# Order of the gathered rows' copy and split, and banks and parts of the last block, in a mixture-of-experts kernel

**Profiler page.** One profiled execution on the slowest core, in us unless ns is written; L12 is line 12 of the kernel. 1 busy time (PEld: TensorE's weight loads), 2 busy tenths in 40 slices (PEclk: granted clock), 3 DMA queues, 4 the chain that ended last, 5 costly groups with the idle time before them and its releaser, 6 DMA issues.

```text
span 478.2 us, 10510 instructions
## 1 busy us (share of the span) xinstructions
PE 465.5 (97%) x3702; PEld 362.6 (76%) x3702; DVE 260.1 (54%) x577; ACT 267.9 (56%) x535; POOL 185.3 (39%) x257
## 2 busy tenths in 40 slices
PE   8998999998999999999999999999999999999996
PEld 5575775676666666678989989898998989886665
DVE  4989799975699987765232323324233232422242
ACT  2555434465568888875465555546555554645441
POOL 3260000588203877431443643554363444313000
PEclk9999999999999999999999999999999999999999
DMA  8914641044124896462131332323142232214411
GB/s 278 362 53 126 215 161 44 23 153 125 34 66 130 275 287 193 144 224 67 35 66 36 47 62 39 58 39 62 34 50 63 36 56 44 24 13 47 175 44 45
DMA packets 31360, 48.27 MB, mean 101 GB/s; under 512 B 4380, under 2 KB 16668, under 8 KB 31296
## 3 DMA queue, kind: packets, MB, share of 16 engines
q1 hardware_dynamic: 21552, 34.62, 22.1%
q0 software_dynamic: 9200, 12.57, 14.7%
q10 hardware_dynamic: 560, 0.41, 0.3%
HBM read 35.71 MB, written 12.93 MB: 102 GB/s over the span
## 4 chain that ended last, share of the span: by engine, by line
PE 73%; DVE 14%; POOL 5%; issue 2%; DMA 2%; ACT 2%; SPq 0%; DVEq 0%; ACTq 0%; POOLq 0%
PE ps L872 20%; PE ps L854 20%; PE ps L788 12%; PE ps L768 11%; PE ps L635 2%; DVE hs L1358 2%; PE ps L805 2%; POOL wr L477 2%; PE ps L602 1%; ACT hs L1031 1%; DVE wr L1212 1%; DVE xres L1329 1%; DMA xres<-in_x 1%; DVE xres L1502 1%; DVE rt L1525 1%
## 5 line engine op out<-in xcount | busy, mean ns | idle before, releaser
L1358 DVE SCALAR_TENSOR_TENSOR hs<-ps,hs 128x512 f16<-128x512 f32 (+1 forms) x156 | 100.0, 642 | 192.4 <-ACT hs L1031 192.4
L1028 ACT ACTIVATE ps<-ps 128x512 f32<-128x512 f32 (+1 forms) x156 | 85.1, 546 | 97.4 <-PE ps L768 52.9
L854 PE MATMUL ps<-rt,wr 128*128 128x256 f16 (+1 forms) x1104 | 117.3, 256 | 1.7 <-DVE rt L1525 1.3
L1031 ACT ACTIVATE hs<-ps 128x512 f16<-128x512 f32 (+1 forms) x156 | 87.1, 559 | 53.6 <-PE ps L872 47.7
L872 PE MATMUL ps<-wr,hs 128*128 x936 | 116.6, 273 | 0.0
L854 PEld LDWEIGHTS ps<-rt,wr 128*128 x1104 | 94.5, 98 | 14.2 <-issue 4.3
L872 PEld LDWEIGHTS ps<-wr,hs 128*128 128x128 f16 x936 | 90.3, 98 | 10.1
L535 POOL DMA_INDIRECT acc_d<-stage,rec_s x39 | 61.9, 1588 | 90.2 <-ACT stage L1094 82.3
L527 POOL DMA_INDIRECT rt<-yn_d,rec_s x39 | 38.9, 998 | 49.1 <-PE ps L805 34.6
L509 POOL DMA_INDIRECT rec_d<-rec,place x32 | 36.3, 1133 | 36.2 <-DVE place L1457 26.8
L788 PE MATMUL ps<-wr,hs 128*128 128x256 f16 x384 | 47.4, 273 | 0.3 <-DVE xres L1502 0.3
(11 more groups left out here) (229 smaller groups left out, 429.0 us busy)
## 6 DMA issues: line engine op xcount, KB each, us to landing
stage<-in_W SPq DMA_DIRECT2D x48, 256.0 KB, 4.0
wr<-in_W SPq DMA_DIRECT2D x32, 256.0 KB, 3.5
xres<-in_x SPq DMA_DIRECT2D x4, 512.0 KB, 9.0
wr<-in_ctxT SPq DMA_DIRECT2D x4, 512.0 KB, 9.2
yn_d<-wr POOLq DMA_DIRECT2D x4, 512.0 KB, 3.4
acc_d<-xres SPq DMA_DIRECT2D x4, 512.0 KB, 4.7
band_d<-wr SPq DMA_DIRECT2D x4, 320.0 KB, 2.2
wr<-band_d SPq DMA_DIRECT2D x4, 256.0 KB, 2.7
```

Source lines behind the costliest of these rows:

```text
L854: last = mm(ps[:, n % RH, f * cols:(f + 1) * cols], wtile(w, a, k, (FU * g + f) * P, P), xst[:, j % RR, c, k, 0:cols], start=(m == 0), sto ...
L1028: act.activation(ps[:, n % RH, 0:cols], ps[:, n % RH, 0:cols], ACT.Gelu, scale=1.0 / (SC * SC)).then_inc(s.g_ready, 1)
L1031: act.activation(hs[:, n % RH, 0, 0:cols], ps[:, n % RH, 0:cols], ACT.Copy, scale=SC).then_inc(s.hi_done, 1)
L1358: v.scalar_tensor_tensor(out=hs[:, n % RH, 1, 0:cols], in0=ps[:, n % RH, 0:cols], scalar=SC, in1=hs[:, n % RH, 0, 0:cols], op0=ALU.mult, o ...
```

**Timings so far.**

| what | value |
|---|---|
| time, median of 3 runs (lowest to highest) | 479.77 us (479.57 to 480.13) |
| time of the profiled execution | 479.92 us |
| its span in the trace | 478.2 us |
| TensorE matmul busy (share of the span) | 465.5 us (97%) |
| VectorE, ScalarE, GpSimd busy | 260.1, 267.9, 185.3 us |
| granted clock of TensorE | 1.00 of full speed |
| chain that ended last, by engine | TensorE 73%, VectorE 14% |
| TensorE busy in 330 to 432 us (routed tiles) | 101.24 of 102.00 us |
| TensorE busy in 432 to 470 us (last shared units) | 37.83 of 38.00 us |
| last two stores, 256 KB each, issue to landing | 2.2 us |

**Computes.**

```python
x = x + jnp.tanh(g_xattn[0]) * xattn(layernorm(x), ctx, ...)   # top lags of an FFT correlation
y = layernorm(x)                                               # 2048 tokens x 256
raw = einsum('bsd,ed->bse', y, centroids)
_, top_idx = top_k(sigmoid(raw + routing_bias), 2)
combine = softmax of sigmoid(raw) at top_idx, spread to 8 experts
h_sh = gelu(einsum('bsd,nfd->bsnf', y, Wfc_sh))                # 2 shared experts, F = 1024
shared_out = einsum('bsnf,ndf->bsd', h_sh, Wproj_sh)
h_r = gelu(einsum('bsd,efd->bsef', y, Wfc_r))                  # 8 routed experts
routed_out = einsum('bsed,bse->bsd', einsum('bsef,edf->bsed', h_r, Wproj_r), combine)
return x + jnp.tanh(g_ffn[0]) * (y + shared_out + routed_out)
```

**Patch.** On ScalarE and VectorE, the copy and the subtraction of tile j+2's rows come before unit 2's gelu and split of tile j+1, not after them. The last block's row tiles go to bank 6 (both halves), bank 7 and bank 4, so only its last row tile waits for an addition of the block before. The last block is added and stored in three parts (512, 256 and 256 columns).

```diff
+ENDING = len(UNITS) - KF
+END_BANK = ((6, 0), (6, 1), (7, 0), (4, 0))
...
         def added(m):
-            return 2 * sum(q <= m for q in LAST)
+            return 2 * sum(q <= m for q in LAST) + (m == LAST[-1])
...
             end = added(UNITS_A + UNITS_C - 1)
-            out(0, TB, end - 2)
-            out(TB, TB + 2, end - 1)
-            out(TB + 2, 2 * TB, end)
-            sp.wait_ge(s.out_done, 16 * 4)
+            out(0, TB, end - 3)
+            out(TB, TB + 2, end - 2)
+            out(TB + 2, TB + 3, end - 1)
+            out(TB + 3, 2 * TB, end)
+            sp.wait_ge(s.out_done, 16 * 5)
...
                 for t in range(TB):
-                    if opens and t % 2 == 0:
+                    if m >= ENDING:
+                        if m == ENDING and t == TB - 1:
+                            pe.wait_ge(s.acc_done, CR + added(m - 1) - 1)
+                    elif opens and t % 2 == 0:
...
-                        out = ps[:, RH + t // 2, (t % 2) * D:(t % 2 + 1) * D]
+                        bank, side = END_BANK[t] if m >= ENDING else (RH + t // 2, t % 2)
+                        out = ps[:, bank, side * D:(side + 1) * D]
                         last = mm(out, hs[:, m % RH, a, t * P:(t + 1) * P], vtile(w, c, f),
-                                  start=(opens and j == 0 and t % 2 == 0), stop=(m in LAST and j == 2),
+                                  start=(opens and j == 0 and side == 0), stop=(m in LAST and j == 2),
                                   skip_group_check=True)
-                    if t == 1 and m == UNITS_A + UNITS_C - 1:
+                    if t in (1, 2) and m == UNITS_A + UNITS_C - 1:
                         last.then_inc(s.half_done, 1)
...
             def rbody(i, j, follows):                 # ScalarE
                 for g in range(RU):
+                    if g == 2 and j + 2 < TILES:
+                        columns(i, j + 2)
                     if j + 1 < TILES:
                         routed_gelu(i, j + 1, g)
-                    if g == 2 and j + 2 < TILES:
-                        columns(i, j + 2)
                 yevac(i, j)
...
-                for h in range(2):                    # VectorE, add_block
-                    if h == 0 and m == UNITS_A + UNITS_C - 1:
-                        v.wait_ge(s.half_done, 1)
-                    else:
-                        v.wait_ge(s.p_done, CR + seq_of(m) + 1)
-                    o = xres[:, b * TB + 2 * h:b * TB + 2 * h + 2, :].rearrange("p n d -> p (n d)")
-                    accumulate(out=o, in0=ps[:, RH + h, :], scalar=gates[:, 0:1], in1=o)
+                if m >= ENDING:
+                    for h, (t, to) in enumerate(((0, 2), (2, 3), (3, 4))):
+                        if to < TB:
+                            v.wait_ge(s.half_done, h + 1)
+                        else:
+                            v.wait_ge(s.p_done, CR + seq_of(m) + 1)
+                        o = xres[:, b * TB + t:b * TB + to, :].rearrange("p n d -> p (n d)")
+                        accumulate(out=o, in0=ps[:, END_BANK[t][0], 0:(to - t) * D], scalar=gates[:, 0:1], in1=o)
+                else:
+                    v.wait_ge(s.p_done, CR + seq_of(m) + 1)
+                    for h in range(2):
+                        o = xres[:, b * TB + 2 * h:b * TB + 2 * h + 2, :].rearrange("p n d -> p (n d)")
+                        accumulate(out=o, in0=ps[:, RH + h, :], scalar=gates[:, 0:1], in1=o)
...
             def rbody(i, j, follows):                 # VectorE
                 for g in range(RU):
+                    if g == 2 and j + 2 < TILES:
+                        tlow(i, j + 2)
                     if j + 1 < TILES:
                         split(i * (RU * RR), BASE_R + RU * (j + 1) + g, cols=(KF // RU) * width(j + 1))
-                    if g == 2 and j + 2 < TILES:
-                        tlow(i, j + 2)
```

**Estimate beforehand.** The prediction took TensorE to bound the kernel wherever the change acts, so only its standstills could be saved: 479.8 - 2.5 (seven waits) - 0.4 (three banks) - 0 (ending) = 476.9 us, range 476.2 to 477.9 us.

**Effect.** The kernel now needs 0.7% less time.

| | before | after |
|---|---|---|
| time, median (lowest to highest), 4 runs each | 479.85 us (479.57 to 480.13) | 476.68 us (476.15 to 477.34) |
| ratio, 95% interval | | 0.993, 0.9918 to 0.9942 |
| span of the profiled execution | 478.2 us | 475.0 us |
| TensorE matmul busy (share) | 465.5 us (97%) | 464.2 us (98%) |

The kernel is 3.17 us faster by the medians. Lines have moved: L862 and L880 are now the routed up- and down-matmuls, L1059 the copy, L1539 the subtraction, L1036 and L1039 the gelu pair, L1366 the split, L1510 the block additions.

A forecast was written before the change was run, and what follows sets the result against it.

The forecast's parts named there:

- Seven waits of a tile's first up-matmuls for the subtraction: Routed stage: TensorE's seven waits for VectorE's subtraction cost 0.36 us each and should vanish, saving 2.5 us.
- the matmul pipeline also drains and refills: Routed stage: the reason given why each wait costs 0.36 us, more than the listed 0.2 us.
- The copy stood behind the gelu pair, and the subtraction behind both the copy and the split: Routed stage, unit 2: this order delays the subtraction; with the change it ends more than a microsecond earlier.
- The gelu would not be late: ScalarE, routed stage: the moved copy fills idle time, so the gelu should not be late; no size given.
- the strongest way to a slower kernel: Fourteen other prepared tiles: ScalarE delays the gelu, TensorE waits 0.36 us each, 5.0 us more, 481.9 us; held unlikely, slower 0.03.
- Three banks: Last block: it starts without waiting for the previous block's additions, saving about 0.4 us of the 0.5 us listed.
- Three additions and stores: Ending: three additions take some 0.2 us longer, the last store is half as large; counted as 0.

**Why the prediction was right.**

The kernel got 3.17 us faster; 476.9 us was forecast and 476.68 us measured. **The main cause is that ScalarE's copy and VectorE's subtraction of the gathered rows now run ahead of unit 2's gelu pair and split: with these two orders alone the routed stage took 206.29 us, as with the whole change, against 209.03 us before.** That is 2.74 of the 3.31 us that the stretches gained; 0.15 us was lost again ahead of the routed stage, before any changed instruction.

- *Seven waits of a tile's first up-matmuls for the subtraction, 0.36 us each, 2.5 us.* Right. At all seven the start of those up-matmuls now follows the six down-matmuls before it after 0.65 or 0.66 us, not 1.01 us: 2.48 us. The other 0.26 us of the 2.74 us lies elsewhere in the routed tiles, at most 0.08 us in one place. The seven are the seven narrow tiles: while TensorE works on one of them, a unit's down-matmuls take 0.65 us instead of the 1.31 us of a wide tile, and the work ahead of the wait had that much less time. Taking the size from the starts was what made it right: the listed waits alone (1.3 us) would have given half. The reason given for the difference, that the matmul pipeline also drains and refills, is not separated by any run.
- *The copy stood behind the gelu pair, and the subtraction behind both the copy and the split.* Right, and neither order does it alone. With the copy alone moved, the subtraction still ran behind the split although the copied rows had been there for more than 2 us; all seven waits stayed and the routed stage took 208.87 us. With the subtraction alone moved, it waited for the late copy; each of the seven waits lost about 0.12 us of its 0.36 us, and the routed stage took 208.21 us. The Trainium skill ("TensorE: Matmul & The Clock Gate", section "Architectural detail: the array is 16× 32×32, not 1× 128×128") says that ScalarE and VectorE take their instructions strictly in the order queued. The trace with the copy alone moved agrees: VectorE stood idle for 1.71 us in front of the split, with the copied rows ready.
- *The gelu would not be late.* Right: behind the copy ScalarE still waited 0.61 us for the matmuls. So the strongest way to a slower kernel, TensorE losing 0.36 us at fourteen other tiles, did not come about: no distance between two starts of TensorE's matmul groups in the routed tiles grew by more than 0.001 us.
- *Three banks, 0.4 us of the 0.5 us listed.* The size was right: the last block's stretch shrank from 17.03 to 16.57 us, and with the ending alone changed to 16.56 us. The reading behind it was not. The 0.5 us are three waits, and only one of them, 0.17 us, stands at this change of block; the other two stand at earlier ones and stayed. From the starts, this change of block cost 0.33 us at the first bank and 0.13 us at the second (1.63 and 1.44 us instead of 1.30 and 1.31 us), and that 0.46 us is what went. As the prediction states it, the agreement was luck.
- *Three additions and stores, nothing.* Slightly too low: the end behind the first addition took 4.23 us before and 4.13 us after. The kernels with the old ending took 4.22 or 4.23 us, those with the new one 4.12 and 4.13 us. The additions do take longer, 1.94 us for three against 1.62 us for two, 0.32 us more and not 0.2 us. The last store, half as large, landed 1.8 us after its issue, where that of before took 2.2 us. The prediction put this gain at nothing, and it is larger than the loss by the additions.

The last store of before and that of after, with its size and the time from issue to landing in us:

```profile
out_y<-xres SPq DMA_DIRECT2D x1, 256.0 KB, 2.2
```

```profile
out_y<-xres SPq DMA_DIRECT2D x1, 128.0 KB, 1.8
```

The chain of waits of after shows what the additions cost. Its columns are the start, the time and the instruction; the first addition has 512 columns, the others 256:

```profile
470.89 0.76 DVE xres L1510
...
471.76 0.49 DVE xres L1510
...
472.35 0.48 DVE xres L1510
```

Half the columns take 0.48 of 0.76 us, so dividing an addition at the end pays only if the store behind it gives the loss back. Here it gave 0.4 us for 0.32 us.

**What to carry to other kernels.**

Where one engine works for two tiles in a fixed order, put the preparation of the later tile into the stretch in which that engine would wait anyway, and move every engine of the chain: here the copy's move without the other took nothing off the seven waits, the subtraction's a third of them (0.82 us of the routed stage), and both together all of them (2.74 us of the stage). Size a standstill of TensorE by the distance between the starts around it against that of an undisturbed pair: 0.36 us stood behind a listed wait of 0.19 us, and, with the subtraction alone moved, 0.23 us behind no listed wait at all. A bank that is free by then removes a wait at the change of an accumulation: here that brought 0.46 us, and no other stretch grew by it.

**What was not expected of the hardware.**

In the profile of the kernel with the ending alone changed, the routed stage started at 218.63 us, 2.0 us later than in the kernel before (216.61), though nothing ahead of it is changed. The rows by stretch of that run have TensorE's busy time first; the granted clock is the first of the last three columns:

```profile
108.00:112.00 4.00, 3.08 (x21) 1.60 (x18) 3.73 (x6) 2.42 (x5) 3.23 (x11) 1.00 0.19 68
112.00:116.00 4.00, 3.01 (x13) 1.59 (x14) 1.55 (x3) 1.17 (x2) 3.55 (x8) 0.78 0.60 194
116.00:120.00 4.00, 4.00 (x77) 3.14 (x76) 1.29 (x2) 1.70 (x3) 3.90 (x8) 0.80 0.19 66
```

The granted clock was 0.78 and 0.80 in two stretches (0.50 from 115 to 117 us), so TensorE was for a part of them at the lower of its two levels, 1.2 GHz and not 2.4. Just before, it had stood twice for GpSimd's normalised rows, as that run's timeline shows:

```profile
112.57 0.66 PE L733 MATMUL ps<-identf,wr 128*128 128x128 f32 x4 [1.32 <-POOL wr L481]
113.65 0.66 PE L733 MATMUL ps<-identf,wr 128*128 128x128 f32 x4 [0.42 <-POOL wr L481]
```

In the kernel before the same two waits took 0.20 and 0.92 us and the clock stayed at 1.00. The two stretches lack (0.22 + 0.20) x 4 us = 1.7 us of full clock, most of the 2.0 us. The Trainium skill ("TensorE: Matmul & The Clock Gate", Part 1) says that a gate sets this clock by how busy TensorE has lately been. The trace agrees as far as the fall came right behind longer waits. The waits alone do not decide it, though. With the copy alone moved they took nearly as long, and the clock stayed at 1.00:

```profile
112.36 0.66 PE L729 MATMUL ps<-identf,wr 128*128 128x128 f32 x4 [1.26 <-POOL wr L477]
113.44 0.66 PE L729 MATMUL ps<-identf,wr 128*128 128x128 f32 x4 [0.42 <-POOL wr L477]
```

```profile
112.00:116.00 4.00, 3.22 (x22) 2.18 (x23) 1.42 (x3) 1.74 (x3) 3.55 (x8) 1.00 0.59 204
```

What else decides is open. The profile with the fall has a mean granted clock of 0.996 over the whole run. Of the 59 runs on the chip of that profile, 15 have a mean of 0.995 or 0.996. In each of the three kernels concerned, the median of these runs lies 1.7 or 1.8 us above that of the others, which is about the 1.7 us above. In the other 14 of them no trace shows where the clock fell, and three runs of the kernel before (481.33 to 481.83 us) were as long at 0.999 or more, so it is not the only cause of long times.
